# State-space part: GpSimd's product released by VectorE's column copy, and B's row requested one step earlier

## The chip, the cores and the metric

The kernel runs on one core of one Trainium2 chip. The metric is device time in microseconds (us). The median of three runs before the change is 1670.99 us (1669.76 to 1676.67).

A core has engines with instruction queues of their own: TensorE (PE in the profile), VectorE (DVE), ScalarE (ACT), GpSimd (POOL) and SyncE (SP), which here only issues DMA transfers. Engines wait for each other through semaphores. The on-chip memories are SBUF and PSUM; TensorE writes its products to PSUM.

## The reference

Four graph layers follow each other on 4096 nodes with 128 features: attention over an adjacency, a graph convolution, a state-space layer, and a layer weighted by distances. Each is added to its input and normalized. The change lies in the state-space layer, cut here to what matters:

```python
dA = jnp.exp(dt[:, :, None] * A[None])
dBu = dt[:, :, None] * B[:, None, :] * u[:, :, None]

def step(hst, inp):
    dAt, dBut, Ct = inp
    hst = dAt * hst + dBut
    return (hst, hst @ Ct)
_, ys = lax.scan(step, jnp.zeros((D_INNER, D_STATE), h.dtype), (dA, dBu, C))
y = ys + u * D_skip
y = y * jax.nn.silu(z)
return y @ w_out
```

There are 256 inner channels (two halves of 128 partitions), 16 states for each channel, and 4096 points in time. A row of B and a row of C belong to each state.

## The kernel before, in words

Nearly two thirds of the time go to other layers first, which the change doesn't touch; the state-space steps begin at about 1072 us. Time is cut into four chunks of 1024 points, and a chunk into 32 steps: step i is one half of the channels (i // 16) and one state (i % 16). In a step

- SyncE fetches B's and C's row of that state, spread over all 128 partitions (512 KB each), into one of four slots of `BC`, which the trace names `adjt` (lines 302 and 305);
- ScalarE computes the decay exp(dt\*A) into PSUM (line 443);
- GpSimd multiplies dt\*u (`feat`) by B's row (line 487). This text calls it the product, the code `dBu`, the trace `s2T`; it has two buffers;
- VectorE runs the recurrence as a scan over 1024 points (line 525), decay from PSUM, product from SBUF, result `hh` (`y` in the trace, four buffers);
- VectorE copies the last column of the result as the state for the next chunk (line 516, 128x1: the column copy), and multiplies the result by C's row into `hC` (line 519, `mT` in the trace: the multiplication). Both of its inputs lie in SBUF;
- TensorE adds `hC` over the 16 states by matmuls with the identity (line 373).

VectorE's order is written out by hand: scan of step i, then column copy and multiplication of step i-1 (`readout(i - 1)`), then, in some steps, a piece of work for the next chunk, then the scan of step i+1. The pieces for the next chunk (`DVE_AHEAD`, lines 495 to 504) are four passes over 128x2048 elements, all inputs in SBUF, in steps 27 to 30 of a chunk that has a next one. The first 8 steps of a chunk are issued ahead of its turn in a loop (`EARLY`), and after the last step of such a piece (step 7 or 31) both readouts that are left follow each other: copy, multiplication, copy, multiplication.

The counters that matter: `m_h` counts scans, `m_st` column copies, `m_hC` multiplications, `m_dBu` products. Each begins with the credits in `CR`. GpSimd's product of step i needs B's row, the scan of step i-2 (it frees the buffer), and, before the change, the multiplication of step i-3. SyncE's queue takes its entries in order: B's row of a step waits for the product four steps before, C's row for the multiplication four steps before.

The chunks run in a loop on every engine (three turns), and the last chunk is written out behind it. At a turn SyncE first waits for the normalized output of the chunk before and stores it (line 313).

Of the kernel before, what the change touches and what calls it, by code (L numbers as in the profile page):

```python
# [25 lines left out]
P = 128  # L26
# [14 lines left out]
DS = 16  # L41
DTR = 8
KC = 4
T = 1024
# [41 lines left out]
def build(nc, A, out):  # L86
    ctx = ExitStack()
    with ctx:
# [93 lines left out]
        bcd = nc.dram_tensor("scratch_bc", [2 * DS, N], F32).ap()  # L182
# [21 lines left out]
        def passed(eng):  # L204

            eng.sem_inc(S["pad"], 1)
# [3 lines left out]
        def rows(ap):  # L210
# [11 lines left out]
        BC = adjt[:, :, :].rearrange("p a n -> p (a n)").rearrange("p (s k t) -> p s k t", k=2, t=T)  # L222
        NB = 4
# [4 lines left out]
        PER = NH * DS  # L228

        CR = {"m_h": 2, "m_dBu": NB, "m_hC": NB, "m_st": 4, "m_y": NHC, "m_yg": 2 * NH, "m_o": 2, "m_yo": 2, "m_x3": 2, "m_lp": 3,  # L230
              "m_bcS": 16, "m_out": 32}
# [27 lines left out]
        def half(ap, a, h):  # L259
            if isinstance(a, int):  # L260
                return ap[:, NH * (a % 2) + h, :]
            return ap[:, bass.ds((a & 1) * NH + h, 1), :].rearrange("p o t -> p (o t)")

        def chunks(eng, ahead, parts, steps, tail, c0):

            for k in range(parts if c0 else 0):
                ahead(k, c0, 0)
            steps(c0, 0, 0, EARLY, True)
            def chunk(c, a, more):
                steps(c, a, EARLY, PER, more)  # L270
                tail(c, a, more, lambda *hooks: steps(c + 1, a + 1, 0, EARLY, True, *hooks) if more else None)
            with eng.Fori(0, NCH - 1) as a:
                chunk(a + c0 if c0 else a, a, True)
            chunk(c0 + NCH - 1, NCH - 1, False)
# [15 lines left out]
        def mamba_sync(q, c0, part=None):  # L290
            def ahead(k, c, a):
                q.wait_ge(S["m_dbcE"], c + 1)
                passed(q)
                q.dma_start(bcd[:, bass.ds(a * T, T)], dbcs[DTR:DTR + 2 * DS, :]).then_inc(S["m_bcS"], 16)
            def steps(c, a, lo, hi, more):
                if lo == 0:
                    q.wait_ge(S["m_bcS"], c * 16 + (CR["m_bcS"] + 16))
                for i in range(lo, hi):
                    n = i % DS
                    q.wait_ge(S["m_dBu"], c * PER + (CR["m_dBu"] + i + 1 - NB))  # L300
                    passed(q)
                    q.dma_start(BC[:, i % NB, 0, :], bcd[n:n + 1, bass.ds(a * T, T)].rearrange("o t -> (o t)").partition_broadcast(P)).then_inc(S[f"m_B{i % NB}"], 16)
                    q.wait_ge(S["m_hC"], c * PER + (CR["m_hC"] + i + 1 - NB))
                    passed(q)
                    q.dma_start(BC[:, i % NB, 1, :], bcd[DS + n:DS + n + 1, bass.ds(a * T, T)].rearrange("o t -> (o t)").partition_broadcast(P)).then_inc(S[f"m_C{i % NB}"], 16)
                    if more and i == SYNC_AHEAD:
                        ahead(0, c + 1, a + 1)
            def tail(c, a, more, early):
                early()
                if not c0:  # L310
                    q.wait_ge(S["m_x3"], c + (CR["m_x3"] + 1))
                    passed(q)
                    q.dma_start(out.rearrange("(t p) d -> p t d", p=P)[:, bass.ds(a * TPC, TPC), :], zo).then_inc(S["m_out"], 16)
            if part is not None:
                return ahead(part, 0, 0)
            chunks(q, ahead, 1, steps, tail, c0)
# [161 lines left out]
        def mamba_gpsimd(g, c0):  # L478
            def steps(c, a, lo, hi, more):
                g.wait_ge(S["m_dtu"], c + 1)  # L480
                for i in range(lo, hi):
                    h, n = i // DS, i % DS
                    g.wait_ge(S[f"m_B{i % NB}"], c * (16 * PER // NB) + 16 * (i // NB + 1))
                    g.wait_ge(S["m_h"], c * PER + (i + 1))
                    g.wait_ge(S["m_hC"], c * PER + (CR["m_hC"] + i - 2))
                    passed(g)
                    g.tensor_tensor(dBu[:, i % 2, :], half(dtu4, a, h), BC[:, i % NB, 0, :], ALU.mult).then_inc(S["m_dBu"], 1)  # L487
            chunks(g, None, 0, steps, lambda c, a, more, early: early(), c0)
# [1029 lines left out]
```

## Time and profile before

| | |
|---|---|
| median of three runs | 1670.99 us |
| the profiled execution | 1678.3 us, its span 1676.4 us |
| VectorE busy | 1273.8 us, 76% |
| TensorE busy | 1335.5 us, 80% |
| GpSimd busy | 347.4 us, 21% |
| state-space steps | from the first product at 1072.4 us to the last scan's start at 1649.2 us |

The page of a profile gives the busy time of each engine, and groups of instructions by line with count, busy time, mean duration and the idle time ahead of them with what ended it. A timeline lists single instructions with start and duration; in square brackets stands how long the engine was idle before and which instruction released it. Instructions of one engine overlap by some hundredths of a us, since they are pipelined.

### The profile page before, as it was taken

To read this page: it belongs to the slowest core of one execution; us is meant where nothing else is said; L and a number is where in the kernel's file an instruction comes from. 1 tells how busy PE (TensorE), PEld (TensorE's weight loads), DVE (VectorE), ACT (ScalarE), POOL (GpSimd) and SP (SyncE) were. 2 spreads that over 40 slices of the span, in tenths; PEclk is the share of its full clock that TensorE was granted. 3 is DMA by queue.
4 is the path that set the end of the run, shared out by engine and by line. 5 is a ranking of instruction groups with operands and counts; after the bars stand their busy time and mean duration, and the time that the engine had idled before them with its cause. 6 is when DMAs were issued, how large, how long until landed. Compare 5 with 4: busy or idle time off the path is not lost.

```text
span 1676.4 us, 29749 instructions
## 1 busy us (share of the span) xinstructions
PE 1335.5 (80%) x9426; PEld 955.3 (57%) x9426; DVE 1273.8 (76%) x2058; ACT 723.9 (43%) x1079; POOL 347.4 (21%) x202
## 2 busy tenths in 40 slices
PE   6288988888888999997998997789477766956454
PEld 5177777777776999996887776533133232313122
DVE  3799999999995666664554323699987996898795
ACT  3666756666662111111222255436434723652321
POOL 0000000000000000000000000165645663564562
PEclk8589999999998999998998999889878978987898
DMA  5156655555543434432332222577647864774772
GB/s 181 75 209 233 236 225 225 225 225 225 225 175 131 158 143 152 158 135 101 123 122 94 113 90 98 179 259 255 242 150 262 284 222 167 257 267 164 266 275 88
DMA packets 82397, 310.76 MB, mean 185 GB/s; under 512 B 10521, under 2 KB 19489, under 8 KB 78241
## 3 DMA queue, kind: packets, MB, share of 16 engines
q1 hardware_dynamic: 82338, 310.11, 51.4%
q8 instruction: 21, 0.34, 0.1%
q14 instruction: 38, 0.31, 0.1%
HBM read 273.88 MB, written 36.19 MB: 185 GB/s over the span
## 4 chain that ended last, share of the span: by engine, by line
PE 40%; DVE 24%; issue 23%; ACT 5%; POOL 3%; DMA 2%; DVEq 2%; SPq 0%; ACTq 0%; POOLq 0%
PE PS L1049 9%; PE PS L1012 7%; PE PS L1016 7%; DVE mT L519 4%; DVE y L525 4%; PE PS L994 3%; POOL s2T L487 3%; PE PS L373 3%; DVE s2T L1316 2%; PE PS L332 2%; ACT PS L443 1%; PE PS L381 1%; PE PS L987 1%; DVE s1r L1296 1%; PE PS L1032 1%
## 5 line engine op out<-in xcount | busy, mean ns | idle before, releaser
L373 PE MATMUL PS<-mT,idf 128*128 128x512 f32 x512 | 286.2, 697 | 165.4 <-DVE mT L519 165.4
L487 POOL TENSOR_TENSOR s2T<-feat,adjt 128x1024 f32<-128x1024 f32 x128 | 321.0, 2508 | 420.1 <-DMA adjt<-scratch_bc 212.4
L525 DVE TENSOR_TENSOR_SCAN y<-PS,state,s2T 128x1024 f32<-128x1024 f32 x128 | 299.1, 2338 | 40.8 <-POOL s2T L487 20.8
L373 PEld LDWEIGHTS PS<-mT,idf 128*128 128x128 f32 x512 | 102.1, 215 | 345.4 <-DVE mT L519 250.3
L443 ACT ACTIVATE PS<-y2b,Aneg 128x1024 f32 (+1 forms) x128 | 142.1, 1116 | 249.9 <-DVE y L525 224.8
L1049 PE MATMUL PS<-y,mT 128*128 128x256 f16 x2048 | 244.8, 281 | 4.1 <-DVE y L1445 2.0
L1049 PEld LDWEIGHTS PS<-y,mT 128*128 128x128 fp8e4 x2048 | 204.3, 101 | 35.3 <-issue 5.6
L519 DVE TENSOR_TENSOR mT<-y,adjt 128x1024 f32<-128x1024 f32 x128 | 177.2, 1385 | 19.5 <-PE PS L373 19.5
L1142 ACT ACTIVATE s1T<-PS 128x1024 fp8e4<-128x1024 bf16 x128 | 130.7, 1023 | 134.7 <-PE PS L987 134.7
L994 PE MATMUL PS<-y,s2T 128*128 128x262 f16 x1024 | 151.3, 295 | 8.8 <-DVE s2T L1316 8.7
L1296 DVE SCALAR_TENSOR_TENSOR s1r<-adjt 128x4096 bf16<-128x4096 f32 x32 | 141.6, 4424 | 9.1 <-DVE deg L1334 5.1
L977 PE MATMUL PS<-y,s1T 128*128 128x262 f16 x1024 | 139.3, 279 | 9.7 <-DVE y L1280 8.3
L1298 DVE SCALAR_TENSOR_TENSOR s1r<-f2row,nf,adjt 128x4096 bf16<-128x4096 f32 x32 | 143.5, 4484 | 3.8
L1134 ACT ACTIVATE mT<-PS 128x1024 fp8e4<-128x1024 bf16 x128 | 127.4, 1022 | 25.5 <-PE PS L966 25.3
L987 PE MATMUL PS<-idb,s1r 128*128 128x128 bf16 x1024 | 86.9, 234 | 56.4 <-DVE s1r L1298 56.0
L1012 PE MATMUL PS<-y1b,s1T 128*128 128x256 f16 x1024 | 119.6, 276 | 7.2 <-DVE y2b L1363 7.2
L994 PEld LDWEIGHTS PS<-y,s2T 128*128 128x128 fp8e4 x1024 | 101.0, 104 | 29.9 <-issue 12.2
L1016 PE MATMUL PS<-y2b,s2T 128*128 128x256 f16 x1024 | 117.0, 273 | 0.0
L1156 ACT ACTIVATE rstd<-mv,sc 128x1 f32<-128x1 f32 x96 | 28.3, 295 | 204.7 <-DVE mv L1397 204.7
L1012 PEld LDWEIGHTS PS<-y1b,s1T 128*128 128x128 fp8e4 x1024 | 101.4, 99 | 20.0 <-issue 7.5
L987 PEld LDWEIGHTS PS<-idb,s1r 128*128 128x128 bf16 x1024 | 74.4, 106 | 67.3 <-DVE s1r L1298 61.4
L977 PEld LDWEIGHTS PS<-y,s1T 128*128 128x128 fp8e4 x1024 | 95.4, 99 | 27.7 <-issue 12.3
(201 smaller groups left out, 1526.8 us busy)
## 6 DMA issues: line engine op xcount, KB each, us to landing
adjt<-scratch_bc SPq DMA_DIRECT2D x256, 512.0 KB, 4.5
adjt<-in_adj_dram SPq DMA_DIRECT2D x32, 2048.0 KB, 7.7
mT<-scratch_mT SPq DMA_DIRECT2D x96, 512.0 KB, 3.2
scratch_s1T<-s1T SPq DMA_DIRECT2D x32, 512.0 KB, 2.7
scratch_mT<-mT SPq DMA_DIRECT2D x32, 512.0 KB, 3.9
s1T<-scratch_s1T SPq DMA_DIRECT2D x32, 512.0 KB, 3.6
tails<-in_L_gnn_h_dram SPq DMA_DIRECT2D x32, 64.0 KB, 1.7
out_dram<-s1r SPq DMA_DIRECT2D x4, 512.0 KB, 3.8
```

Of the source, the lines that this page charges most:

```text
L373: ins = p.matmul(PS[:, sums_at(h) + b, :], idf[:], hC[i % NHC][:, b * BANK:(b + 1) * BANK], start=False, stop=(n == DS - 1))
L443: s.activation(decay(i), half(dt4, a, h), ACT.Exp, scale=Aneg[:, h, n:n + 1]).then_inc(S["m_dA"], 1)
L487: g.tensor_tensor(dBu[:, i % 2, :], half(dtu4, a, h), BC[:, i % NB, 0, :], ALU.mult).then_inc(S["m_dBu"], 1)
L519: v.tensor_tensor(hC[i % NHC], hh[:, i % 4, :], BC[:, i % NB, 1, :], ALU.mult).then_inc(S["m_hC"], 1)
L525: v.tensor_tensor_scan(hh[:, i % 4, :], decay(i), dBu[:, i % 2, :], state[:, i:i + 1], ALU.mult, ALU.add).then_inc(S["m_h"], 1)
L977: p.matmul(PS[:, 2 * op, 0:2 * COLS], s1T[:, op, j * P:(j + 1) * P], y1[:, j, :], start=(j == 0), stop=(j == NT - 1))
L987: ins = p.transpose(bank[:, k * P:(k + 1) * P], s1r[:, par, j * P:(j + 1) * P], idb[:])
L994: ins = p.matmul(PS[:, 2 * op + 1, 0:2 * COLS], s2T[:, op, j * P:(j + 1) * P], y2[:, j, :], start=(j == 0), stop=(j == NT - 1))
L1012: p.matmul(PS[:, 2 * par, 0:2 * D], s1T[:, par, j * P:(j + 1) * P], y1b[:, j, :], start=(j == 0), stop=(j == NT - 1))
L1016: ins = p.matmul(PS[:, 2 * par + 1, 0:2 * D], s2T[:, par, j * P:(j + 1) * P], y2b[:, j, :], start=(j == 0), stop=(j == NT - 1))
L1049: ins = p.matmul(PS[:, par, 0:2 * D], mT[:, par, j * P:(j + 1) * P], y[:, j, 0:2 * D], start=(j == 0), stop=(j == NT - 1))
L1296: ch(v.scalar_tensor_tensor(out=s1r[:, par, :], in0=adjt[:, par, :], scalar=0.0, in1=adjt[:, par, :], op0=ALU.is_gt, op1=ALU.not_equal, ac ...
```

## The change

GpSimd's third wait becomes one for the column copy of step i-3 in place of the multiplication of step i-3. And SyncE requests B's row of step i+1 ahead of C's row of step i, within each run of steps.

```diff
--- before.py
+++ after.py
@@ -295,14 +295,18 @@
             def steps(c, a, lo, hi, more):
                 if lo == 0:
                     q.wait_ge(S["m_bcS"], c * 16 + (CR["m_bcS"] + 16))
+                def row(k, i):
+
+                    done = ("m_dBu", "m_hC")[k]
+                    q.wait_ge(S[done], c * PER + (CR[done] + i + 1 - NB))
+                    passed(q)
+                    n = DS * k + i % DS
+                    q.dma_start(BC[:, i % NB, k, :], bcd[n:n + 1, bass.ds(a * T, T)].rearrange("o t -> (o t)").partition_broadcast(P)).then_inc(S[f"m_{'BC'[k]}{i % NB}"], 16)
+                row(0, lo)
                 for i in range(lo, hi):
-                    n = i % DS
-                    q.wait_ge(S["m_dBu"], c * PER + (CR["m_dBu"] + i + 1 - NB))
-                    passed(q)
-                    q.dma_start(BC[:, i % NB, 0, :], bcd[n:n + 1, bass.ds(a * T, T)].rearrange("o t -> (o t)").partition_broadcast(P)).then_inc(S[f"m_B{i % NB}"], 16)
-                    q.wait_ge(S["m_hC"], c * PER + (CR["m_hC"] + i + 1 - NB))
-                    passed(q)
-                    q.dma_start(BC[:, i % NB, 1, :], bcd[DS + n:DS + n + 1, bass.ds(a * T, T)].rearrange("o t -> (o t)").partition_broadcast(P)).then_inc(S[f"m_C{i % NB}"], 16)
+                    if i + 1 < hi:
+                        row(0, i + 1)
+                    row(1, i)
                     if more and i == SYNC_AHEAD:
                         ahead(0, c + 1, a + 1)
             def tail(c, a, more, early):
@@ -482,7 +486,8 @@
                     h, n = i // DS, i % DS
                     g.wait_ge(S[f"m_B{i % NB}"], c * (16 * PER // NB) + 16 * (i // NB + 1))
                     g.wait_ge(S["m_h"], c * PER + (i + 1))
-                    g.wait_ge(S["m_hC"], c * PER + (CR["m_hC"] + i - 2))
+
+                    g.wait_ge(S["m_st"], c * PER + (CR["m_st"] + i - 2))
                     passed(g)
                     g.tensor_tensor(dBu[:, i % 2, :], half(dtu4, a, h), BC[:, i % NB, 0, :], ALU.mult).then_inc(S["m_dBu"], 1)
             chunks(g, None, 0, steps, lambda c, a, more, early: early(), c0)
```

GpSimd's queue, the first products of the state-space part (operation, names of the tiles, semaphores waited for). Before:

```order
L487 TENSOR_TENSOR s2T<-feat,adjt 128x1024 [waits m_hC,m_h,m_dtu,m_B0]
L487 TENSOR_TENSOR s2T<-feat,adjt 128x1024 [waits m_hC,m_B1,m_h]
L487 TENSOR_TENSOR s2T<-feat,adjt 128x1024 [waits m_hC,m_B2,m_h]
L487 TENSOR_TENSOR s2T<-feat,adjt 128x1024 [waits m_hC,m_B3,m_h]
L487 TENSOR_TENSOR s2T<-feat,adjt 128x1024 [waits m_hC,m_B0,m_h]
```

The same place after:

```order
L492 TENSOR_TENSOR s2T<-feat,adjt 128x1024 [waits m_st,m_h,m_dtu,m_B0]
L492 TENSOR_TENSOR s2T<-feat,adjt 128x1024 [waits m_st,m_B1,m_h]
L492 TENSOR_TENSOR s2T<-feat,adjt 128x1024 [waits m_st,m_B2,m_h]
L492 TENSOR_TENSOR s2T<-feat,adjt 128x1024 [waits m_st,m_B3,m_h]
L492 TENSOR_TENSOR s2T<-feat,adjt 128x1024 [waits m_st,m_B0,m_h]
```

The order of the products is the same; `m_st` stands where `m_hC` stood.

SyncE's queue, the first rows of a chunk; a row that waits for `m_dBu` is one of B, a row that waits for `m_hC` one of C. Before:

```order
L302 DMA adjt<-scratch_bc 128x1024 [waits m_bcS,m_dBu]
L305 DMA adjt<-scratch_bc 128x1024 [waits m_hC]
L302 DMA adjt<-scratch_bc 128x1024 [waits m_dBu]
L305 DMA adjt<-scratch_bc 128x1024 [waits m_hC]
L302 DMA adjt<-scratch_bc 128x1024 [waits m_dBu]
L305 DMA adjt<-scratch_bc 128x1024 [waits m_hC]
```

The same place after:

```order
L304 DMA adjt<-scratch_bc 128x1024 [waits m_bcS,m_dBu]
L304 DMA adjt<-scratch_bc 128x1024 [waits m_dBu]
L304 DMA adjt<-scratch_bc 128x1024 [waits m_hC]
L304 DMA adjt<-scratch_bc 128x1024 [waits m_dBu]
L304 DMA adjt<-scratch_bc 128x1024 [waits m_hC]
L304 DMA adjt<-scratch_bc 128x1024 [waits m_dBu]
```

The second B row moved ahead of the first C row, and so on to the end of a run of steps, where two C rows stand together. The same number of transfers is issued.

## Rows read from the trace of the kernel before

**Rows 1.** The page, its part 5: the costliest groups of instructions, two of the state-space part.

```profile
L487 POOL TENSOR_TENSOR s2T<-feat,adjt 128x1024 f32<-128x1024 f32 x128 | 321.0, 2508 | 420.1 <-DMA adjt<-scratch_bc 212.4
...
L519 DVE TENSOR_TENSOR mT<-y,adjt 128x1024 f32<-128x1024 f32 x128 | 177.2, 1385 | 19.5 <-PE PS L373 19.5
```

**Rows 2.** Timeline of VectorE and GpSimd, one step (start us, us, engine, line, operation).

```profile
1321.27 2.34 DVE L525 TENSOR_TENSOR_SCAN y<-PS,state,s2T 128x1024 f32<-128x1024 f32 x1
1321.53 2.35 POOL L487 TENSOR_TENSOR s2T<-feat,adjt 128x1024 f32<-128x1024 f32 x1 [1.26 <-DVE mT L519]
1323.53 0.12 DVE L516 COPY state<-y 128x1 f32<-128x1 f32 x1
1323.58 1.38 DVE L519 TENSOR_TENSOR mT<-y,adjt 128x1024 f32<-128x1024 f32 x1
1325.14 2.36 POOL L487 TENSOR_TENSOR s2T<-feat,adjt 128x1024 f32<-128x1024 f32 x1 [1.26 <-DVE mT L519]
```

**Rows 3.** The same timeline in the last chunk, written out without a loop.

```profile
1573.01 1.47 DVE L519 TENSOR_TENSOR mT<-y,adjt 128x1024 f32<-128x1024 f32 x1
1574.74 2.35 POOL L487 TENSOR_TENSOR s2T<-feat,adjt 128x1024 f32<-128x1024 f32 x1 [1.35 <-DVE mT L519]
```

**Rows 4.** Lines 519 and 487 over the whole run: durations in ns, min/median/max.

```profile
L519 DVE TENSOR_TENSOR mT<-y,adjt x128: 1206/1384/2630, 1090.8 to 1652.7; 128x1024 f32<-128x1024 f32 x128
...
L487 POOL TENSOR_TENSOR s2T<-feat,adjt x128: 2337/2348/4228, 1072.4 to 1645.9; 128x1024 f32<-128x1024 f32 x128
```

**Rows 5.** Timeline, two places where multiplication and product overlap.

```profile
1114.84 1.21 DVE L519 TENSOR_TENSOR mT<-y,adjt 128x1024 f32<-128x1024 f32 x1
1115.03 3.23 POOL L487 TENSOR_TENSOR s2T<-feat,adjt 128x1024 f32<-128x1024 f32 x1 [1.26 <-DVE mT L519]
...
1269.25 2.34 POOL L487 TENSOR_TENSOR s2T<-feat,adjt 128x1024 f32<-128x1024 f32 x1 [1.55 <-DMA adjt<-scratch_bc]
1270.05 2.63 DVE L519 TENSOR_TENSOR mT<-y,adjt 128x1024 f32<-128x1024 f32 x1
```

**Rows 6.** Timeline where a pass of 2048 columns for the next chunk follows.

```profile
1191.21 1.37 DVE L519 TENSOR_TENSOR mT<-y,adjt 128x1024 f32<-128x1024 f32 x1
1192.51 2.28 DVE L495 SCALAR_TENSOR_TENSOR s1r<-feat,s1r 128x2048 f32<-128x2048 f32 x1
1192.76 4.22 POOL L487 TENSOR_TENSOR s2T<-feat,adjt 128x1024 f32<-128x1024 f32 x1 [1.26 <-DVE mT L519]
```

**Rows 7.** Timeline at the end of a chunk, two multiplications in a row.

```profile
1364.40 1.79 DVE L519 TENSOR_TENSOR mT<-y,adjt 128x1024 f32<-128x1024 f32 x1
1366.18 1.21 DVE L519 TENSOR_TENSOR mT<-y,adjt 128x1024 f32<-128x1024 f32 x1
1366.37 3.22 POOL L487 TENSOR_TENSOR s2T<-feat,adjt 128x1024 f32<-128x1024 f32 x1 [1.26 <-DVE mT L519]
```

**Rows 8.** Timeline, where VectorE waits for ScalarE or TensorE.

```profile
1288.07 1.22 DVE L519 TENSOR_TENSOR mT<-y,adjt 128x1024 f32<-128x1024 f32 x1 [2.25 <-PE PS L373]
1291.50 2.35 DVE L525 TENSOR_TENSOR_SCAN y<-PS,state,s2T 128x1024 f32<-128x1024 f32 x1 [2.20 <-ACT PS L443]
...
1385.04 1.23 DVE L519 TENSOR_TENSOR mT<-y,adjt 128x1024 f32<-128x1024 f32 x1 [4.67 <-PE PS L373]
```

**Rows 9.** Busy time of a stretch (us, engines, clock granted, DMA share, GB/s).

```profile
1300.00:1320.00 20.00, 19.12 (x43) 6.68 (x42) 20.00 (x19) 12.24 (x11) 12.74 (x6) 1.00 0.79 277
```

**Rows 10.** Timeline behind a turn of the loop.

```profile
1258.74 0.36 SPq L302 DMA_DIRECT2D adjt<-scratch_bc  x1
1262.76 2.34 POOL L487 TENSOR_TENSOR s2T<-feat,adjt 128x1024 f32<-128x1024 f32 x1 [13.44 <-DMA adjt<-scratch_bc]
1265.14 2.35 DVE L525 TENSOR_TENSOR_SCAN y<-PS,state,s2T 128x1024 f32<-128x1024 f32 x1 [9.68 <-POOL s2T L487]
1265.36 2.34 POOL L487 TENSOR_TENSOR s2T<-feat,adjt 128x1024 f32<-128x1024 f32 x1 [0.26 <-DMA adjt<-scratch_bc]
```

**Rows 11.** DMA issues: KB each, median us from issue to landing.

```profile
adjt<-scratch_bc SPq DMA_DIRECT2D x256, 512.0 KB, 4.5
```

## The prediction

> **What bounds the kernel now.** The page's costliest groups come first [rows 1]. GpSimd's 128 products are busy for 321.0 us and idle for 420.1 us ahead of them, so GpSimd is not short of time; VectorE's 128 multiplications are almost never idle beforehand (19.5 us, all for TensorE). The timeline of one step comes next [rows 2]: scan, column copy and multiplication stand without a gap on VectorE, so VectorE's own work is the bound of such a step. From the scan's start at 1321.27 to the copy are 2.26 us, to the multiplication 0.05 more, and a multiplication that takes 1.21 us lets the next scan begin about 1.13 us after its own start: 3.44 us for a step. The multiplication took 1.38, so the step takes 3.61.
>
> Why 1.38? The durations say 1.206 at least and 1.384 in the middle [rows 4]. The product of 1321.53 to 1323.88 still runs for 0.30 us when the multiplication starts at 1323.58 [rows 2], and it costs 0.17. In the last chunk the product starts about 0.09 later behind the multiplication that releases it (1.35 us idle, not 1.26), overlaps more, and the multiplication takes 1.47 [rows 3]. Two places show the rule [rows 5]. Where the multiplication started 0.19 us ahead of the product, it took its 1.21, and the product grew from 2.35 to 3.23, ending 2.21 after the multiplication. Where the product started first, with 1.54 us left, the multiplication took 2.63, which is 1.42 more. So the later of the two stands still until about 0.12 us before the end of a product, or until the end of the multiplication. The scan runs beside a product at 2.34 in every case. The wait for the multiplication of step i-3 thus starts the product behind the multiplication, beside a scan that it doesn't disturb; what is left of conflict is the product's tail.
>
> **The change part by part.**
>
> *The release.* The column copy stands 0.05 us ahead of the multiplication in VectorE's queue [rows 2], and its end releases the product about 0.3 to 0.4 us after its start (0.12 for the copy, then the 0.18 from the end of the multiplication at 1324.96 to the product at 1325.14, or 0.27 in the written-out chunk). The multiplication has begun by then, as in the first place of [rows 5]. The product stands still until it ends and finishes 2.21 us later. The next multiplication starts 3.44 - 1.21 = 2.23 after that end. So the tail no longer touches it, by 0.02 us as recorded and by some 0.14 as the conflict counts. Product and scan keep their slack, since a product has its step's end to be ready. The relief is at most 128 x (1.385 - 1.206) = 22.9 us [rows 1, 4]. Off it come four multiplications in each of three chunks that stand ahead of a wait for ScalarE or TensorE and so end nothing (2.25 and 2.20 us of idle time): 12 x 0.17 = 2.0 [rows 8]. Off it come also the 0.58 us of the one at each chunk's end that took 1.79, because the product beside it waits for the next chunk's inputs and starts as late as before: 3 x 0.58 = 1.7 [rows 7]. This leaves 19.2. TensorE is busy for 19.12 of 20 us in one such stretch [rows 9] and could hide another 1 or 2; I leave that to the range.
>
> *B's row.* A product would need its row about 1.2 us earlier. Before, the row is requested about two steps ahead of use, 7.2 us, against 4.5 to landing [rows 11]; the new order requests it a step earlier still, so no step waits for it. C's row is issued behind one more wait, for a product that ends before the multiplication that C's own wait names; it keeps four steps' time. Nothing else stands in SyncE's queue there. Behind a turn of the loop, where SyncE's first request goes out at 1258.74 and VectorE has stood for 9.68 us [rows 10], B's second row lands ahead of C's first: up to the 0.26 us that the second product waited, so I take 0.2 x 3 = 0.6 us of gain. The wait itself stays, since the first row stands where it stood. The total of the first two parts is -19.8.
>
> *What the earlier release collides with.* The released product now waits in front of a taken port while VectorE works. Two kinds of place have a second SBUF-to-SBUF instruction right behind the multiplication. First, the passes of 2048 columns [rows 6]: before, the pass had started 0.25 us ahead of the product, which stood still (4.22 us) while the pass kept its 2.28. Now the product has started during the multiplication of 1191.21 and is waiting when that ends. If it gets the port there, the pass, which would start 0.07 before the multiplication's end, stands until 2.21 - 0.12 = 2.09 after it: about 2.15 us, on VectorE, where nothing hides it. There are three in each of three chunks (the product at the fourth pass waits for that pass's result): 9 x 2.15 = 19.4. The trace shows no such handover, so its cost lies between 0 and 19.4. I take 19.4, since each overlap in [rows 5] went to the one that started first, and here that is the product.
>
> Second, two multiplications in a row, with only a copy between [rows 7]: at the end of three chunks and after the first eight steps, four places, each up to 2.09 - 0.01: 8.3 us in all, or 0. Behind the chunk ends VectorE soon waits 4.67 us for TensorE [rows 8], whose sums follow these multiplications, and part of the delay may vanish there; I take the middle, 4. After the other turns of the loop no product is waiting.
>
> The Trainium skill ("SBUF — State Buffer", section "Who interferes with whom") says that a VectorE instruction with two SBUF inputs and a GpSimd instruction that reads SBUF exclude each other, and that whichever issues first holds the shared pair for the whole instruction. [Rows 5] agree (1.42 and 0.88 us of standstill). By that rule the product, issued ahead of the pass, would get the port between the two, and the sum stays at the full 19.4; were the lock kept over VectorE's next instruction, the sum would lose it.
>
> The sum is -19.8 + 19.4 + 4 = +3.6 us. On the profiled execution (1678.3, that is the span of 1676.4 and 1.9 around it) that gives 1681.9. This execution lies 7.3 us above the median of 1671.0, so I put the same difference on the median: 1674.6, or 1675.
>
> **The rivals.**
>
> *VectorE keeps the port over neighbouring instructions.* For it: the pass starts 0.07 us ahead of the multiplication's end [rows 6], so the port might never be seen free. Against it: [rows 5] and the order of starting. If it keeps it at both kinds of place, the time is 1671 - 19.8 = 1651. If it keeps it only without a gap, and loses it where a copy stands between, 1671 - 19.8 + 4 = 1655.
>
> *The port becomes the bound, slower.* A multiplication and a product together hold the port for nearly the whole 3.44 us, and only 0.14 us of margin is worked out above. If products end more than 0.14 us later than in [rows 5] (unhindered they take 2.34 to 2.36 [rows 2, 10]), each multiplication is stretched as now, the relief is lost and the collisions are paid: 1671 + 19.4 + 4 = 1694. Against it: 2.21 is read from a product that was stopped in just this way.
>
> *It changes nothing.* If the product came no earlier because its other wait (the scan of step i-2, which ends beside the copy) takes longer to pass, all stays: 1671. For it: that wait now ends about together with the copy's. Against it: even 0.8 us more would still let the product start during the multiplication.
>
> **How the numbers follow.** The forecast has 0.43; VectorE keeping the port at both places 0.24, at one 0.18; the port as the bound 0.08; no change or another cause 0.07. A measurement of this kernel can tell about 0.5% from no change, 8.4 us. The forecast's own range is 1667 to 1683 (the full 8.3, TensorE's stretch, half the passes). Faster: 0.24 and 0.17 from the two cases of a kept port, 0.04 from the forecast's low end and the rest: 0.45. Within 0.5%: 0.33 of the forecast, 0.05 of the others: 0.38. Slower: 0.08 of the forecast, 0.08 of the bound, 0.01: 0.17. The range reaches from 1650 to 1685, which leaves out most of the slower case and the tails.
>
> **What would show it.** Multiplications at 1.21 us in the steady steps, products at about 3.2, steps of 3.44 us: the relief. Passes of line 495's kind at about 4.4 us with products at 3.2 beside them: the handover; passes at 2.28 with products above 5 us: VectorE keeps the port, and the time is near 1651 to 1655. The second multiplication of a pair at 3.3 or 1.21 tells the same for the pairs. Steady multiplications above 1.3 us would make the relief wrong, and idle time of GpSimd that a DMA ends, in other places than behind a turn, the part on B's row.

## The result, and the profile after

The changed kernel takes 1680.62 us in the median (1677.28 to 1682.42), the one before 1670.99 beside it. The medians are 9.6 us apart; the ratio of the two is put at 1.0053 [1.0037, 1.0069], which is 8.9 us more. Timed again beside other kernels it was 1680.87 and 1.0078 [1.0049, 1.0108]. The forecast was 1675 from a sum of +3.6 us: the time lies in the stated range and in the forecast's own of 1667 to 1683, 5.6 us above the forecast, and the change is slower by about as much as can just be told from no change. The first profile of the kernel after shows an execution of 1680.89 us with a span of 1679.0.

The two groups of [rows 1] in the page of the kernel after (line 519 is now 524, line 487 is 492; busy time, mean ns, idle time ahead):

```profile
L492 POOL TENSOR_TENSOR s2T<-feat,adjt 128x1024 f32<-128x1024 f32 x128 | 372.2, 2912 | 372.3 <-DMA adjt<-scratch_bc 213.8
...
L524 DVE TENSOR_TENSOR mT<-y,adjt 128x1024 f32<-128x1024 f32 x128 | 170.3, 1331 | 15.6 <-PE PS L377 15.6
```

GpSimd is busy for 51 us more, for the same 128 products: a product that stands still in front of a running multiplication counts as busy. The multiplications lost only 6.9 us of 177.2 although nearly all of them are faster, so some of them must be much slower. The minimum, median and maximum by line show it (answer to [rows 4]; the three passes of 2048 columns beneath):

```profile
L524 DVE TENSOR_TENSOR mT<-y,adjt x128: 1204/1212/3300, 1089.0 to 1655.2; 128x1024 f32<-128x1024 f32 x128
L492 POOL TENSOR_TENSOR s2T<-feat,adjt x128: 2339/3067/3339, 1072.0 to 1647.5; 128x1024 f32<-128x1024 f32 x128
...
L500 DVE SCALAR_TENSOR_TENSOR s1r<-feat,s1r x4: 2293/4432/4439, 1044.7 to 1495.4; 128x2048 f32<-128x2048 f32 x4
L504 DVE TENSOR_TENSOR s1r<-s1r x4: 2291/4428/4430, 1052.9 to 1503.2; 128x2048 f32<-128x2048 f32 x4
L507 DVE TENSOR_TENSOR y2b<-y2b,s1r x4: 2293/4429/4434, 1061.3 to 1511.0; 128x2048 f32 x3, 128x2048 f32<-128x2048 f32 x1
```

The median multiplication fell from 1.384 to 1.212 us. The median product grew from 2.348 to 3.067. Each pass has one instance at 2.29, the one ahead of the first chunk, where no product runs, and three at 4.43.

One steady step, from the timelines of VectorE and GpSimd (answer to [rows 2]):

```profile
1321.46 2.34 DVE L530 TENSOR_TENSOR_SCAN y<-PS,state,s2T 128x1024 f32<-128x1024 f32 x1
1323.72 0.12 DVE L521 COPY state<-y 128x1 f32<-128x1 f32 x1
1323.76 1.21 DVE L524 TENSOR_TENSOR mT<-y,adjt 128x1024 f32<-128x1024 f32 x1
1324.89 2.34 DVE L530 TENSOR_TENSOR_SCAN y<-PS,state,s2T 128x1024 f32<-128x1024 f32 x1
...
1324.12 3.07 POOL L492 TENSOR_TENSOR s2T<-feat,adjt 128x1024 f32<-128x1024 f32 x1 [0.37 <-DVE state L521]
```

From scan to scan are 3.43 us (3.61 before). The product begins 0.36 after the start of the multiplication, stands still, and ends at 1327.19, 2.22 after the multiplication's end at 1324.97. The next multiplication starts about when it has ended.

A pass (answer to [rows 6]), the end of a chunk ([rows 7]) and the steps behind a turn of the loop ([rows 5, 10]), from the same timelines:

```profile
1340.95 1.21 DVE L524 TENSOR_TENSOR mT<-y,adjt 128x1024 f32<-128x1024 f32 x1
1342.09 4.43 DVE L500 SCALAR_TENSOR_TENSOR s1r<-feat,s1r 128x2048 f32<-128x2048 f32 x1
...
1341.30 3.07 POOL L492 TENSOR_TENSOR s2T<-feat,adjt 128x1024 f32<-128x1024 f32 x1 [0.37 <-DVE state L521]
...
1369.97 1.79 DVE L524 TENSOR_TENSOR mT<-y,adjt 128x1024 f32<-128x1024 f32 x1
1371.68 0.14 DVE L521 COPY state<-y 128x1 f32<-128x1 f32 x1
1371.74 3.30 DVE L524 TENSOR_TENSOR mT<-y,adjt 128x1024 f32<-128x1024 f32 x1
...
1268.09 4.65 DVE L530 TENSOR_TENSOR_SCAN y<-PS,state,s2T 128x1024 f32<-128x1024 f32 x2 [10.31 <-POOL s2T L492]
1272.65 0.13 DVE L521 COPY state<-y 128x1 f32<-128x1 f32 x1
1272.70 1.48 DVE L524 TENSOR_TENSOR mT<-y,adjt 128x1024 f32<-128x1024 f32 x1
```

The pass follows the multiplication without a gap (1342.09 against an end at 1342.16), and yet the product that had waited since 1341.30 gets the port: it ends at 1344.37, and the pass at 1346.52 instead of about 1344.4. The second multiplication of the pair takes 3.30 us instead of 1.21. Behind the turn the multiplication that took 2.63 now takes 1.48.

There is a third kind of place, which the prediction doesn't name: VectorE waits for TensorE between a column copy and its own multiplication. The trace of the kernel after, step 12 of the first chunk:

```profile
1134.27 0.13 DVE L521 COPY state<-y 128x1 f32<-128x1 f32 x1
1135.38 2.73 DVE L524 TENSOR_TENSOR mT<-y,adjt 128x1024 f32<-128x1024 f32 x1 [0.98 <-PE PS L377]
1138.81 2.35 DVE L530 TENSOR_TENSOR_SCAN y<-PS,state,s2T 128x1024 f32<-128x1024 f32 x1 [0.70 <-ACT PS L447]
...
1134.68 2.35 POOL L492 TENSOR_TENSOR s2T<-feat,adjt 128x1024 f32<-128x1024 f32 x1 [0.38 <-DVE state L521]
```

The copy releases the product, the multiplication isn't ready yet, and so the product starts first: the multiplication takes 2.73 us, against 1.23 in the second profile of before. It costs no time here, since the scan behind it waits for ScalarE anyway, now for 0.70 us and in that profile for 2.20. In the repeat of experiment 4 such a place does cost 0.73 us, at the start of the last chunk.

Where the time went is read best by laying the starts of the 128 scans of two traces against each other. The first profile of before doesn't serve as the base: its 127 steps from the first scan to the last took 562.97 us, those of a second profile of the same kernel 554.09 (experiment 7). Against the second, the kernel after takes 567.25, +13.2 us, in these parts, each the sum of the differences of single steps: nine passes +18.9 (2.0, 2.15, 2.15 in each of three chunks); four pairs +8.05 (1.76, then 2.09 to 2.10); waits for TensorE and ScalarE +5.2 (the starts of chunks 3 and 4 +1.40 and +1.52, step 14 of chunks 2 and 3 +1.01 and +1.25); the two steps behind each of the three turns -3.4; one early step -0.6; all other steps -14.9. The second execution isn't neutral either: its 1665.12 us lie 3.3 us below the median of the kernel before on its chip (1668.44). So the +13.2, and the +5.2 of waits in it, are on the high side; the times say 8.9 and, from 1.0078, 13.0.

### The profile page after: what moved, and what is told of

Read it like the earlier page. It is cut to its first block, busy times and chain, and to the rows that moved or that the text cites. A ratio compares the mean times of both kernels' runs of the same rounds, so it can differ in the third digit from the quotient of the medians.

```text
span 1679.0 us, 29749 instructions
## 1 busy us (share of the span) xinstructions
PE 1331.5 (79%) x9426; PEld 951.9 (57%) x9426; DVE 1287.5 (77%) x2058; ACT 724.2 (43%) x1079; POOL 399.1 (24%) x202
## 4 chain that ended last, share of the span: by engine, by line
PE 40%; DVE 22%; issue 21%; ACT 7%; POOL 4%; DMA 3%; DVEq 2%; ACTq 0%; SPq 0%; POOLq 0%
PE PS L1054 9%; PE PS L1017 7%; PE PS L1021 7%; POOL s2T L492 4%; PE PS L999 4%; DVE y L530 3%; PE PS L377 3%; DVE s2T L1321 2%; PE PS L336 2%; ACT PS L447 2%; DMA adjt<-scratch_bc 2%; DVE mT L524 2%; PE PS L992 1%; DVE s1r L1301 1%; PE PS L385 1%
## 5 line engine op out<-in xcount | busy, mean ns | idle before, releaser
L492 POOL TENSOR_TENSOR s2T<-feat,adjt 128x1024 f32<-128x1024 f32 x128 | 372.2, 2912 | 372.3 <-DMA adjt<-scratch_bc 213.8
L524 DVE TENSOR_TENSOR mT<-y,adjt 128x1024 f32<-128x1024 f32 x128 | 170.3, 1331 | 15.6 <-PE PS L377 15.6
```

What stands on the lines that cost most here:

```text
L524: v.tensor_tensor(hC[i % NHC], hh[:, i % 4, :], BC[:, i % NB, 1, :], ALU.mult).then_inc(S["m_hC"], 1)
```

## The experiments

The *port* is here what the multiplication and the product can't use at the same time [rows 5]; the scan runs at 2.32 to 2.35 us with a product beside it or without. The theory: a product that begins beside the multiplication waits in front of the port and gets it when the multiplication ends. That is a gain where a scan follows, and 2.1 us lost where another VectorE instruction with both inputs in SBUF follows. The main rival: the losses come from elsewhere (rows of B, TensorE), and passes and pairs are stretched for another reason. Unless it is said otherwise, an edit is made on the kernel after. Ratios are to the kernel before, run on the same chip; differences of ratios are turned into us by 1670. The intervals of the ratios reach 2.4 to 4.9 us to either side, so a difference of two is good to some 4 to 6 us.

**1. The release alone**, SyncE's order as before; the edit is against the kernel before.

```diff
-                    g.wait_ge(S["m_hC"], c * PER + (CR["m_hC"] + i - 2))
+                    g.wait_ge(S["m_st"], c * PER + (CR["m_st"] + i - 2))
```

> Only the first part of the change: the product is released by the column copy, SyncE's order is that of before. Theory (the port): the same as the changed kernel, ratio to before 1.005, with multiplications of 1.21 us in the steady steps and passes of 4.43 us, since a row of B is requested 6 us ahead of use and lands in 4.5 to 4.9; at the three turns of the loop the second product waits 0.3 us for its row. Rival (the rows carry the change): products wait for their rows in the steady steps, GpSimd's idle time by DMA grows by some us in each chunk, and the ratio is 1.01 or more.

Measured: 1684.43 us, 1.0084 [1.0055, 1.0113], and 574.36 us for the 127 steps, 7.1 more than the kernel after. The theory's 1.005 is missed and the rival's 1.01 not reached, but the rival's sign is there: products wait for rows in the steady steps. Of this kernel, the reasons for GpSimd's idle time (us, times), and one place from the timeline:

```profile
  DMA adjt<-scratch_bc: 248.7, 49
...
1175.12 0.33 SPq L302 DMA_DIRECT2D adjt<-scratch_bc  x1
...
1182.60 2.35 POOL L488 TENSOR_TENSOR s2T<-feat,adjt 128x1024 f32<-128x1024 f32 x1 [2.56 <-DMA adjt<-scratch_bc]
...
1183.50 2.53 DVE L520 TENSOR_TENSOR mT<-y,adjt 128x1024 f32<-128x1024 f32 x1
```

In the kernel after, GpSimd waits for rows 16 times, 213.8 us: 165.9 ahead of the first product, 39.4 at the three turns, and 8.5 in twelve other places (nine of them the fourth to eighth product behind a turn). Here it is 49 times, with 166.3, 40.2 and 42.2 us. The row requested at 1175.12 was waited for until 1182.60; by the trace it landed 7.23 us after its request. A product that is late by so much starts ahead of a multiplication again and stretches it (2.53). What this costs in time isn't clear: 1.0084 stands against 1.0053 and 1.0078 for the kernel after, and of the 7.1 us between the traces 3.7 lie at the turns and 3.1 are longer waits for TensorE at the starts of three chunks, at a granted clock of 0.72 (see experiment 7). I had judged the order before by the median landing of 4.5 us [rows 11]; a tenth of the rows took more than 6.6 there and more than 6.9 here.

**2. The rows alone**: the old wait, SyncE's new order.

```diff
-                    g.wait_ge(S["m_st"], c * PER + (CR["m_st"] + i - 2))
+                    g.wait_ge(S["m_hC"], c * PER + (CR["m_hC"] + i - 2))
```

> Only the second part: B's row requested a step earlier, the product released by the multiplication as before. Theory (the port): no change, ratio 0.9985 to 1.001 (0.6 us of gain or less at the turns of the loop), multiplications at 1.38 us, passes at 2.28. Rival (the rows cost something, through C's rows or through more traffic at the turns): part of the measured 8.9 us is here, ratio 1.002 or more.

Measured: 1667.06 us, 0.9991 [0.9974, 1.0008]; in a later repeat 1668.36, 0.9978 [0.996, 0.9996]. By the two comparisons the order by itself is worth 1.5 and 3.7 us, the first not clear of nothing; the rival (1.002 or more) falls. This kernel is the base for what follows.

**3. The old wait at the passes only** (the products of steps 29 to 31 of a chunk).

```diff
-                    g.wait_ge(S["m_st"], c * PER + (CR["m_st"] + i - 2))
+                    by = "m_hC" if i in (29, 30, 31) else "m_st"
+                    g.wait_ge(S[by], c * PER + (CR[by] + i - 2))
```

> The changed kernel, but the products of steps 29, 30 and 31 of a chunk, which meet the passes of 2048 columns, are released by the multiplication as before. Theory (the port): the nine passes go back from 4.43 to 2.28 us, 9 x 2.1 = 18.9 us less than the changed kernel, so about 10 us less than before: ratio 0.994. Rival (the delay at the passes is hidden or given back elsewhere): within 4 us of the changed kernel, ratio 1.003 to 1.005.

Measured: 1662.27 us, 0.9958 [0.9943, 0.9973]. The passes of this kernel are at their old length:

```profile
L500 DVE SCALAR_TENSOR_TENSOR s1r<-feat,s1r x4: 2278/2284/2292, 1045.0 to 1483.3; 128x2048 f32<-128x2048 f32 x4
```

Against the trace of the kernel after, each pass is 2.15 us shorter, 6.45 in a chunk. In the times it is 1.0053 - 0.9958 = 15.9 us, and 1.0078 - 0.9958 = 20.0 with the repeat of the kernel after (comparisons with the kernel before, on different chips). The expected 0.994 lies just outside the interval; the rival (1.003 to 1.005) falls.

**4. The old wait at passes and pairs** (steps 1 and 9 as well).

```diff
-                    by = "m_hC" if i in (29, 30, 31) else "m_st"
+                    by = "m_hC" if i in (1, 9, 29, 30, 31) else "m_st"
```

> As the kernel with the old wait in steps 29 to 31, and the old wait also in steps 1 and 9, whose products meet two multiplications in a row. Theory (the port): the second multiplication of the four pairs goes back from 3.30 to 1.21 us, another 8 us less: 18 us less than before, ratio 0.989. Rival (behind the end of a chunk VectorE waits for TensorE anyway): half of the 8 us or less, ratio 0.992 to 0.994.

Measured: 1654.47 us, 0.9902 [0.9877, 0.9927]; in a later repeat 1652.15, 0.9886 [0.9862, 0.9909]. This kernel beats the kernel before and the one after. The pairs are worth 0.9958 - 0.9902 = 9.4 us, or 7.8 by the medians of the two on one chip. The end of a chunk in it, VectorE and GpSimd, to be laid beside the pair above:

```profile
1355.16 1.78 DVE L524 TENSOR_TENSOR mT<-y,adjt 128x1024 f32<-128x1024 f32 x1
...
1356.93 1.21 DVE L524 TENSOR_TENSOR mT<-y,adjt 128x1024 f32<-128x1024 f32 x1
...
1357.12 3.22 POOL L492 TENSOR_TENSOR s2T<-feat,adjt 128x1024 f32<-128x1024 f32 x1 [1.26 <-DVE mT L524]
```

The product starts 1.26 us after the end of the one before it, not at once, finds the second multiplication running, and stands still in VectorE's place. Between experiments 2 and 4 only the relief of the steady steps is left: -14.9 us, and -15.4 between the repeats.

**5. The converse of 3: the new wait at the passes only.**

```diff
-                    by = "m_hC" if i in (29, 30, 31) else "m_st"
+                    by = "m_st" if i in (29, 30, 31) else "m_hC"
```

> The reverse of the third kernel: products are released by the multiplication as before, except those of steps 29, 30 and 31, which the column copy releases; B's rows as in the change. Theory (the port goes to the product that waits): only the nine passes grow from 2.28 to 4.43 us, 19 us more than the kernel with the rows alone, ratio 1.010 to 1.0115. Rival (the passes cost only in company of the other early products): ratio 1.00 to 1.004.

Measured: 1686.62 us, 1.0101 [1.0076, 1.0127]. The multiplications have their old median, the passes the new length:

```profile
L524 DVE TENSOR_TENSOR mT<-y,adjt x128: 1206/1382/1911, 1086.9 to 1660.6; 128x1024 f32<-128x1024 f32 x128
...
L500 DVE SCALAR_TENSOR_TENSOR s1r<-feat,s1r x4: 2293/4430/4432, 1042.8 to 1496.0; 128x2048 f32<-128x2048 f32 x4
```

Beside experiment 2 that is 1.0101 - 0.9991 = 18.4 us, and 20.5 beside its repeat (again over two chips): nine early products, and nothing else, cost about the 19.4.

**6. VectorE's order changed instead of the wait**: the pass stands ahead of copy and multiplication (old wait in steps 1 and 9 alone).

```diff
+                    if more:
+                        for k in DVE_AHEAD.get(i, ()):
+                            ahead(k, c + 1, a + 1)
                     if i > lo:
                         readout(i - 1)
-                    if more:
-                        for k in DVE_AHEAD.get(i, ()):
-                            ahead(k, c + 1, a + 1)
```

> The changed kernel with the old wait in steps 1 and 9, and VectorE's pass of 2048 columns moved ahead of the column copy and the multiplication of the step before, so that it stands behind a scan. Theory (the port goes to the product that waits): the released product has ended by then and the next one isn't released yet, so the passes take 2.28 us though every product near them is released by the column copy, and the time is that of the kernel with the old wait at both places: ratio 0.989 to 0.991. Rival (a product in the neighbourhood slows a pass in any order): passes of 3 us or more, ratio 0.994 to 1.00.

Measured: 1660.49 us, 0.9942 [0.992, 0.9964]. The passes are free of products and so are the multiplications behind them, which a scan follows:

```profile
1334.20 2.27 DVE L504 TENSOR_TENSOR s1r<-s1r 128x2048 f32<-128x2048 f32 x1
1336.38 0.15 DVE L521 COPY state<-y 128x1 f32<-128x1 f32 x1
1336.44 1.22 DVE L524 TENSOR_TENSOR mT<-y,adjt 128x1024 f32<-128x1024 f32 x1
1337.58 2.34 DVE L530 TENSOR_TENSOR_SCAN y<-PS,state,s2T 128x1024 f32<-128x1024 f32 x1
```

So what counts is not the pass but what stands behind the instruction beside which a product is released. The theory was right on the passes and missed the time, which lies in the rival's range above experiment 4. Run again on one chip with it:

> The kernel with the pass ahead of column copy and multiplication once more, beside the one with the old wait at both places on the same chip. Theory: the same time as that within 3 us, since both take each pass at 2.28 us. Rival (the pass in its new place delays the multiplication behind it, and TensorE's sums at the chunk's end with it): 4 us or more above it, as the two first runs on different chips had it (0.9942 and 0.9902).

> The kernel with the old wait at passes and pairs once more, beside the rows alone on the same chip. Theory (the relief of 19 us is on VectorE's path, a few us are given back at waits for TensorE): 13 to 17 us less than the rows alone, ratio 0.990 to 0.992. Rival (most of the relief is given back): 10 us or less, ratio 0.994 or more.

Measured: 1658.87 us, 0.9928 [0.9908, 0.9947], against 0.9886 [0.9862, 0.9909] for the repeat of experiment 4: 7 us apart, not within 3. (The repeat of experiment 4 lies 15.4 us below the rows alone, as its theory had it.) In both pairs of profiles VectorE waits more often and longer for TensorE's sums in this kernel. The row of the waits (total us, times, longest) of experiment 4, and then of this one:

```profile
DVE mT L524 <- PE PS L377: 16.2, 6, 4.4
```

```profile
DVE mT L524 <- PE PS L377: 18.5, 7, 4.5
```

In the repeats it is 13.8 in 6 waits and 17.1 in 8. The added waits stand at the ends of chunks, and they cost more than their length. The end of the second chunk in the repeat of this kernel:

```profile
1351.58 1.22 DVE L524 TENSOR_TENSOR mT<-y,adjt 128x1024 f32<-128x1024 f32 x1
1353.26 3.14 DVE L524 TENSOR_TENSOR mT<-y,adjt 128x1024 f32<-128x1024 f32 x1 [0.41 <-PE PS L377]
...
1352.97 2.35 POOL L492 TENSOR_TENSOR s2T<-feat,adjt 128x1024 f32<-128x1024 f32 x1 [1.41 <-DVE mT L524]
```

The first multiplication releases the product, as before the change; but the second one waits 0.41 us for TensorE, the product starts in that gap, and the second multiplication takes 3.14 us instead of 1.21. The end of the third chunk has the same (3.25), and so has one end in the first profile of this kernel (3.10). Against the repeat of experiment 4 each of the two costs 1.84 us from scan to scan, 3.7 of the 6.6 by which the 127 steps of the two repeats differ (546.17 and 539.58). Another 2.15 is a longer wait for TensorE at the start of the last chunk, at a granted clock of 0.72 against 1.00; the rest is small and of either sign. VectorE waits for TensorE inside a pair at four of the six chunk ends of this kernel and at none of the 36 in the other traces. So it belongs to the new order, in which a pass delays the multiplications behind it and with them TensorE's sums by 2.3 us; that this delay is the reason is argued, not isolated by a run.

**7. The kernel before, once more**, for a second profile.

> The kernel before once more, for a second profile of it. Theory (a profiled execution of before differs from another by TensorE's clock alone): its waits for TensorE in step 3 of chunks 2 to 4 and behind the turns of the loop differ by some us from the first profile's, its multiplications (1.38 us) and passes (2.28 us) don't. Rival: the two profiles agree within 1 us in the state-space part.

Measured: 1665.12 us in a single run. Multiplications (1.383 us in the median) and passes (2.28) are those of the first profile, and the waits differ, as the theory had it. The waits of VectorE for TensorE's sums in the state-space part, in the first profile of before:

```profile
DVE mT L519 <- PE PS L373: 19.5, 6, 4.7
```

and in the second:

```profile
DVE mT L519 <- PE PS L373: 10.4, 6, 3.2
```

These 9.1 us are as much as the whole difference of 8.9 between the two. The stretch of 12 us up to the multiplication of step 3 in the third chunk, in the first (stretch, length, TensorE busy, granted clock, DMA share, GB/s):

```profile
1376.49:1388.49 12.00, 11.88 (x42) 0.82 0.43 159
```

and in the second:

```profile
1366.91:1378.91 12.00, 10.68 (x48) 1.00 0.64 214
```

TensorE, busy for 11.88 and 10.68 of the 12 us, had a granted clock of 0.82 of full speed in the one and 1.00 in the other, that is, part of the stretch at 1.2 GHz or all of it at 2.4. The kernel after has 0.89 there, experiment 2 1.00, experiment 4 0.87. All fourteen traces of this case, with three such waits in each, sort by the granted clock; here it is taken over the 12 us ahead of the multiplication that waits (0.72 in the first trace above). The wait is 1.76 us in all eight places at 1.00, 3.1 to 3.4 us in the sixteen at 0.84 to 0.86, and 3.7 to 4.7 us in the eighteen at 0.72.

The kernel after, too, was taken again:

> The changed kernel on the same chip as these, for the differences: ratio 1.004 to 1.007, passes of 4.43 us, second multiplications of a pair 3.30 us.

Measured: 1680.87 us, 1.0078 [1.0049, 1.0108], a little above what was expected; 568.43 us for the steps (567.25 in the first), median multiplication 1.211, passes and pairs at 4.43 and 3.30.

**8. The new wait at the pairs only** (steps 1 and 9), and the repeat of experiment 2 beside it.

```diff
-                    by = "m_st" if i in (29, 30, 31) else "m_hC"
+                    by = "m_st" if i in (1, 9) else "m_hC"
```

> Products are released by the multiplication as before, except those of steps 1 and 9, which the column copy releases; B's rows as in the change. Theory (the port goes to the product that waits, and TensorE gives nothing back): the second multiplication of the four pairs takes 3.3 us, 8.3 us more than the kernel with the rows alone, ratio 1.003 to 1.0055. Rival (TensorE's wait behind the chunk ends hides it): 2 us or less, ratio 0.999 to 1.001.

> The kernel with the rows alone once more, on the chip of the two below, to size the relief. Ratio 0.998 to 1.000.

Measured: 1677.96 us, 1.0035 [1.0021, 1.005], against 0.9978 [0.996, 0.9996] for the rows alone (expected 0.998 to 1.000): 9.5 us. The theory holds and the rival falls. The passes keep their length, and four multiplications take 3.30 us, the maximum here:

```profile
L524 DVE TENSOR_TENSOR mT<-y,adjt x128: 1208/1384/3304, 1088.8 to 1653.5; 128x1024 f32<-128x1024 f32 x128
...
L500 DVE SCALAR_TENSOR_TENSOR s1r<-feat,s1r x4: 2279/2280/2292, 1044.7 to 1494.2; 128x2048 f32<-128x2048 f32 x4
```

## Why the prediction was right, and where a term was mis-sized

The mechanism was right in each place it named: gain at the steady steps, loss at the passes and the pairs. The third kind of place, a multiplication that itself waits, was missing. The terms, in us; "by trace" are the parts told of above, against the second profile of before:

| term | predicted | by trace | by single edits, timed |
|---|---|---|---|
| relief of the steady steps | -19.2 | -15.5 | -14.9 and -15.4 (2 to 4) |
| B's row, turns | -0.6 | -3.4 | -1.5 and -3.7 (2) |
| passes | +19.4 | +18.9 | +15.9 or +20.0 (3), +18.4 or +20.5 (5) |
| pairs | +4 | +8.05 | +9.4 (4) and +9.5 (8) |
| waits for TensorE, ScalarE | none | +5.2 | within the others |
| sum | +3.6 | +13.2 | about +6 to +14 |

- *The release.* The product begins 0.40 us after the start of the column copy (0.3 to 0.4 worked out), ends 2.22 after the multiplication (2.21), and the step is 3.43 (3.44). The port doesn't become the bound: steady multiplications take 1.21 us, though a product ends just as the next one starts (1283.52 and 1283.54, for example). That rival falls, and so does "nothing changes".
- *VectorE keeps the port.* It falls: all nine passes and all four pairs show the handover, the passes without any gap. The rule of the Trainium skill ("SBUF — State Buffer", section "Who interferes with whom"), that the one that issued first holds the shared pair, agrees with 2.28 to 4.43 us for a pass and 1.21 to 3.30 for a multiplication. I had given the rival 0.42 in all; the weight that the order of starting in [rows 5] had should have been more.
- *The pairs.* This is the term that was mis-sized. I halved it since VectorE waits for TensorE soon after [rows 8], and took that wait as cover. The trace gives 8.05, experiments 4 and 8 give 9.4 and 9.5: all of the 8.3 and not half of it. And the waits at the starts of the chunks didn't shrink to make room: with the pairs slow alone (experiment 8) they are 4.27, 3.78 and 3.39 us, with the rows alone 4.61, 1.76 and 1.76. That would fit sums of TensorE that come later when the multiplications ahead of them do, so that the wait moves along with the delay; no run isolates it, and the clock has a part in these waits. A wait is cover only where what it waits for doesn't depend on the delayed work, which has to be checked first.
- *The relief and TensorE.* By trace the steps gave 15.5 of the 19.2, and the times agree (14.9 and 15.4). The 19.2 started from the mean of all multiplications, in which the long ones behind the turns (1.76 to 2.63 us) are contained; their gain is in the -3.4 of the turns, and the two terms together are -18.9 against -19.8. But waits for TensorE and ScalarE took 5.2 us back by trace. I had left TensorE's part to the range; it belongs into the sum. How much of it the change itself causes stays open. Between the traces of experiments 2 and 4 the starts of three chunks give 1.14, 1.63 and 1.63 back, between their repeats -1.22, 1.62 and 0.73. Five of these six go with the granted clock there; the 0.73 is the third kind of place again, a multiplication of 1.95 us behind its wait. Of the 24 such places in kernels that release early in the steady steps one is at the full clock, of the 18 in the others seven; this suggests that the tighter steps have a part in it, and doesn't show it.
- *The base.* The sum was put on an execution that lay 7.3 us above the median, and the difference carried over. But its waits for TensorE were 9.1 us longer than in a second execution of the same kernel, at a lower granted clock: the 4.67 of [rows 8] is 1.76 there. The page of one profile doesn't tell that from the kernel's own.
- *B's row.* "No step waits for it" was nearly right for the new order: twelve products besides the first ones of a run of steps wait for a row, 0.15 to 1.35 us each, 8.5 in all, and one of these (at 1287.95) stretches a multiplication to 2.00 us. The working behind it was too kind, since it set the request's lead against the median landing: in the order of before, with the same lead less 1.2 us, 45 products wait, 42.2 us in all. In time the release alone is at 1.0084, against 1.0053 and 1.0078 with the new order, which doesn't settle what the rows are worth there (experiment 1). At the turns the gain was larger than the 0.6: -3.4 by trace.

The time was between "no change" and "slower": 0.5% by the first comparison, 0.8% by the second. I had 0.17 on slower; with the pairs in full (8.3) the sum would have been +7.9, and with the 5.2 us of waits +13.1.

## What to carry to other kernels

Where two engines share a port, the released instruction doesn't have to avoid the other one, it has to be placed in front of something that leaves the port alone: released beside a multiplication that a scan follows it slowed nothing here (1.21 and 2.34 us), beside one that another SBUF-to-SBUF instruction follows it cost 2.1 us each time. It also has to meet an engine that is not held up: where VectorE waited for TensorE at that point, the product started first, under the new wait (2.73 us) and under the old (3.14 us). So choose the release by step: the early one where a scan follows, the late one in the 5 steps of 32 where a pass or a second multiplication does, gives 0.9902 [0.9877, 0.9927] and 0.9886 [0.9862, 0.9909] where the early one everywhere gives 1.0053 and 1.0078. And take a slack against the longest landings of a transfer, not against the median. Before stretches of two kernels are laid against each other, a second profile of the one before tells how much they differ by themselves.

## What the runs showed of the hardware that was not expected

- The waiting engine gets the port between two VectorE instructions even where the second is recorded as starting 0.07 us ahead of the first one's end (passes of 4.43 us instead of 2.28). The forecast took it so, but no trace of the kernel before showed it.
- A wait of 0.30 to 0.44 us ahead of a multiplication let a product in first, and then the multiplication took 3.10 to 3.25 us instead of 1.21; with a wait of 0.09 us the multiplication was first and took 1.23 (experiment 6).
- Two profiles of one unchanged kernel differ by 8.9 us in the state-space part, along with TensorE's granted clock in short stretches (0.82 and 1.00): VectorE's wait at the start of a chunk is 1.76 us at 1.00 and 3.7 to 4.7 at 0.72.
- With products and rows earlier, a row takes longer to land, for the same 256 transfers of 512 KB: 4.9 us in the median against 4.5 and 4.6 in the two profiles of before, and a tenth of the rows takes more than 8.5 us against 6.6. Either part of the change alone has a median of 4.8 to 4.9. The page of the kernel after:

```profile
adjt<-scratch_bc SPq DMA_DIRECT2D x256, 512.0 KB, 4.9
```
